# A transformer layer on one core: another TensorE batch order, and two normalisations and one product on GpSimd

### What does this kernel compute?

```python
h = _L0_tok_ref(x, L0_tok_W, L0_tok_b, L0_tok_pos_emb)
h = jnp.concatenate([h, txt], axis=1)
h = h + _L0_attn_ref(_layernorm(h, axis=-1), L0_attn_W_qkv, L0_attn_b_qkv, L0_attn_W_out, L0_attn_b_out)
h = h + _L0_ffn_ref(_layernorm(h, axis=-1), L0_ffn_weight, L0_ffn_ln_gamma, L0_ffn_ln_beta)
...
    x = inputs @ W_qkv + b_qkv
    x = x.reshape(Bv, HEADS, Sv, -1)
    q, k, v = jnp.split(x, 3, axis=-1)
    qk = jnp.einsum('bhse,bhte->bhst', q, k) * scale
    attn = jax.nn.softmax(qk + mask, axis=-1)
    sa = jnp.einsum('bhst,bhte->bhse', attn, v).reshape(Bv, Sv, -1)
    return sa @ W_out + b_out
...
    xn = (x - mu) * jax.lax.rsqrt(var + LN_EPS) * ln_gamma + ln_beta
    gamma = jnp.max(jnp.abs(xn))
    xq = jnp.clip(xn * QB / gamma, -QB + EPS, QB - EPS)
    y = jnp.einsum('bsd,du->bsu', xq, w_q)
```

### What does the change do?

TensorE's order within a step t was: stages of part -1, half the scores, part 0, the other half, part 1, values of t - 2, part 2, turn of t - 1, part 3. It becomes: parts -1 and 0, all scores, values, part 1, turn, parts 2 and 3. PT holds 96 instead of 128 columns for each pair of slots. GpSimd computes z1 (at t = 7 of the iteration before), sa (t = 1) and z2 (t = 6, behind the low parts of q and k), which VectorE computed at t = 0, 2 and 6.

```diff
--- before.py
+++ after.py
@@ -101,7 +101,7 @@
         Sm = [sb(f"Sm{i}", [P, SLOTS, S]) for i in range(2)]
         mx = [sb(f"mx{i}", [P, SLOTS]) for i in range(2)]
         Pr = [sb(f"Pr{i}", [P, SLOTS, SP2]) for i in range(2)]
-        PT = [sb(f"PT{i}", [P, 4, P]) for i in range(2)]
+        PT = [sb(f"PT{i}", [P, 4, 2 * S]) for i in range(2)]
         OT = sb("OT", [P, S, 32])
 
         O = sb("O", [P, S, 32])
@@ -207,28 +207,25 @@
         def pe_iteration(pe, s, par, prev, cur, nxt, emb):
             for t in range(8):
                 pe_stages(pe, s, par, prev, nxt, emb, t, -1)
-                if cur:
-                    pe_scores(pe, s, par, t, 0, prev)
                 pe_stages(pe, s, par, prev, nxt, emb, t, 0)
                 if cur:
-                    pe_scores(pe, s, par, t, 1, prev)
-                pe_stages(pe, s, par, prev, nxt, emb, t, 1)
+                    pe_scores(pe, s, par, t, prev)
                 if u := unit(s, par, t - 2, prev, cur):
                     pe_values(pe, *u)
-                pe_stages(pe, s, par, prev, nxt, emb, t, 2)
+                pe_stages(pe, s, par, prev, nxt, emb, t, 1)
                 if u := unit(s, par, t - 1, prev, cur):
                     pe_turn(pe, *u)
+                pe_stages(pe, s, par, prev, nxt, emb, t, 2)
                 pe_stages(pe, s, par, prev, nxt, emb, t, 3)
 
-        def pe_scores(pe, s, par, t, part, prev):
+        def pe_scores(pe, s, par, t, prev):
 
             c, hh = t % 4, t // 4
-            if part == 0:
-                if t == 0:
-                    pe.wait_ge(qk_t, after(s, 6, 6))
-                if t >= 2 or prev:
-                    pe.wait_ge(s_ev, after(s, 8, t - 1))
-            for slot in range(4 * part, 4 * part + 4):
+            if t == 0:
+                pe.wait_ge(qk_t, after(s, 6, 6))
+            if t >= 2 or prev:
+                pe.wait_ge(s_ev, after(s, 8, t - 1))
+            for slot in range(8):
                 for v in range(2):
                     g = 16 * hh + 2 * slot + v
                     for low in range(2):
@@ -236,8 +233,7 @@
                                               qT16[par][32 * c:32 * c + 32, g * S:(g + 1) * S, 1],
                                               kT16[par][32 * c:32 * c + 32, g * S:(g + 1) * S, 1 - low],
                                               start=(low == 0), stop=(low == 1))
-            if part == 1:
-                mm.then_inc(s_mm, 1)
+            mm.then_inc(s_mm, 1)
 
         def pe_turn(pe, us, up, un):
 
@@ -263,7 +259,7 @@
                     for hu in range(2):
                         mm = nc.tensor.matmul(psO[hu][32 * c:32 * c + D + 1, (2 * kk + v) * S:(2 * kk + v + 1) * S],
                                               vT[up][64 * hu:64 * hu + S, g, :],
-                                              PT[un % 2][64 * hu:64 * hu + S, kk, 64 * v:64 * v + S],
+                                              PT[un % 2][64 * hu:64 * hu + S, kk, S * v:S * v + S],
                                               start=True, stop=True)
             mm.then_inc(o_mm, 1)
 
@@ -398,7 +394,8 @@
                     act.wait_ge(p_mm, after(us, 8, un + 1))
                     if un >= 2 or not (us == 0):
                         act.wait_ge(o_mm, after(us, 8, un - 1))
-                    nc.scalar.activation(PT[un % 2][:], psP[:], ACT.Copy).then_inc(p_ev, 1)
+                    nc.scalar.activation(PT[un % 2][:].rearrange("p k (v s) -> p k v s", v=2),
+                                         psP[:].rearrange("p k (v s) -> p k v s", v=2)[:, :, :, 0:S], ACT.Copy).then_inc(p_ev, 1)
                 if prev and t == 7:
                     act_norm2(act, s - 1, 1)
                 if cur:
@@ -476,6 +473,7 @@
 
 
         def pool_iteration(pool, s, par, prev, cur, nxt, emb):
+            n = s + 1
             for t in range(8):
                 if cur:
 
@@ -491,14 +489,39 @@
                     h = H[:, s + 1:s + 2, :].rearrange("p a (r e) -> p (a r) e", r=R)
                     nc.gpsimd.tensor_tensor(h, h, bo_sb[:].unsqueeze(1).to_broadcast([P, R, E]),
                                             ALU.add).then_inc(h_bias, 1)
+                if prev and t == 1:
+                    pool.wait_ge(o_rc, after(s - 1, 1, 1))
+                    if nxt:
+                        pool.wait_ge(h_mm, after(n, 2, 2))
+                    nc.gpsimd.tensor_tensor(sa[:].rearrange("p r (j e) -> p (r j) e", e=D), O[:, :, 0:D],
+                                            rc.unsqueeze(2).to_broadcast([P, S, D]), ALU.mult).then_inc(o_sa, 1)
                 if prev and t == 5:
 
                     power(pool, s - 1, av2, mv2, ve2, 1.0 + FFN_LN_EPS, FFN_LN_EPS * LN_EPS, pw2, zz2, rs2, r2)
 
                 if nxt and t in (3, 4, 6):
                     pool_low(pool, s + 1, (3, 4, 6).index(t))
+                if prev and t == 6:
+                    pool_norm(pool, s - 1, mv2, rs2, r2, z2, zz2)
                 if emb and t == 4:
                     power1(pool, s + 2)
+                if emb and t == 7:
+                    pool_norm1(pool, s + 2)
+
+        def pool_norm1(pool, s):
+
+            if s >= 1:
+                pool.wait_ge(h_mm, after(s - 1, 2, 2))
+            if s >= 3:
+                pool.wait_ge(c_mm, after(s - 3, 2, 2))
+            pool_norm(pool, s, mv1, rs1, r1, z1, zz1)
+
+        def pool_norm(pool, s, mv, rs, ready, z, done):
+
+            pool.wait_ge(ready, after(s, 1, 1))
+            for r in range(R):
+                nc.gpsimd.tensor_scalar(z[:, r, :].unsqueeze(1), H[:, s:s + 1, r * E:(r + 1) * E], mv[:, r, 0:1],
+                                        rs[:, r:r + 1], ALU.subtract, ALU.mult).then_inc(done, 1)
 
         def pool_low(pool, s, r):
 
@@ -539,13 +562,6 @@
                                                    ALU.mult, ALU.add).then_inc(s_ev, 1)
                     dve.wait_ge(s_ev, after(s, 8, t + 1))
                     nc.vector.tensor_reduce(mx[t % 2][:], Sm[t % 2][:], AX.X, ALU.max).then_inc(s_max, 1)
-                if nxt and t == 0:
-                    dve.wait_ge(r1, after(n, 1, 1))
-                    if not (s == -1):
-                        dve.wait_ge(h_mm, after(s, 2, 2))
-                    for r in range(R):
-                        nc.vector.tensor_scalar(z1[:, r, :].unsqueeze(1), H[:, n:n + 1, r * E:(r + 1) * E], mv1[:, r, 0:1],
-                                                rs1[:, r:r + 1], ALU.subtract, ALU.mult).then_inc(zz1, 1)
                 if emb and t == 0:
                     dve_embed(dve, s + 2, par)
                 if nxt and t == 1:
@@ -557,17 +573,13 @@
                 if prev and t == 1:
 
                     dve.wait_ge(o_ev, after(s - 1, 2, 2))
+                    if s >= 2:
+                        dve.wait_ge(o_sa, after(s - 2, 1, 1))
                     nc.vector.transpose(O[:], OT[:]).then_inc(o_t, 1)
                     dve.wait_ge(o_t, after(s - 1, 1, 1))
                     nc.vector.reciprocal(rc, O[:, :, D]).then_inc(o_rc, 1)
                 if nxt and t == 2:
                     dve_project(dve, n, p, 0, 0)
-                if prev and t == 2:
-                    dve.wait_ge(o_rc, after(s - 1, 1, 1))
-                    if not (s == 1):
-                        dve.wait_ge(c_mm, after(s - 2, 2, 2))
-                    nc.vector.tensor_tensor(sa[:].rearrange("p r (j e) -> p (r j) e", e=D), O[:, :, 0:D],
-                                            rc.unsqueeze(2).to_broadcast([P, S, D]), ALU.mult).then_inc(o_sa, 1)
                 if nxt and t == 2:
                     dve_project(dve, n, p, 0, 1)
                 if prev and t == 2 and not (s < 2):
@@ -591,16 +603,11 @@
                     dve_project(dve, n, p, 2, 1)
                 if prev and t == 5:
                     dve.wait_ge(w_ev, after(s - 1, 3, 3))
+                    if s >= 2:
+                        dve.wait_ge(zz2, after(s - 2, 3, 3))
                     stats(dve, s - 1, st2, mv2, bn2, av2)
                 if nxt and t == 5:
                     dve_turn(dve, n, p, 1)
-                if prev and t == 6:
-                    dve.wait_ge(r2, after(s - 1, 1, 1))
-                    if not (s == 1):
-                        dve.wait_ge(t_mm, after(s - 2, 2, 2))
-                    for r in range(R):
-                        nc.vector.tensor_scalar(z2[:, r, :].unsqueeze(1), H[:, s - 1:s, r * E:(r + 1) * E],
-                                                mv2[:, r, 0:1], rs2[:, r:r + 1], ALU.subtract, ALU.mult).then_inc(zz2, 1)
                 if nxt and t == 7:
                     dve_turn(dve, n, p, 2)
 
@@ -614,6 +621,8 @@
 
             dve.wait_ge(ld_e[par], (s - par) * 24 + 48)
             dve.wait_ge(ld_t[par], (s - par) * 16 + 32)
+            if s >= 1:
+                dve.wait_ge(zz1, after(s - 1, 3, 3))
             stats(dve, s, st1, mv1, bn1, av1)
 
         def dve_embed(dve, s, par):
@@ -743,6 +752,7 @@
                 pool.wait_ge(wq_all, 1)
```

(1 more changed line is left out.)

### Where does the old version spend its time?

How to read it: one execution, slowest core, us unless ns; L and a number is a source line. 1 busy time by engine, 2 the same in 40 slices (tenths; PEclk the granted TensorE clock), 3 DMA queues, 4 the chain that set the end, 5 groups by cost and what they waited for, 6 DMA issues and landing times.

```text
span 702.8 us, 23927 instructions
## 1 busy us (share of the span) xinstructions
PE 575.6 (82%) x10400; PEld 424.6 (60%) x10400; DVE 535.9 (76%) x999; ACT 348.9 (50%) x675; POOL 307.6 (44%) x333
## 2 busy tenths in 40 slices
PE   4374989998989898989898989898999899853554
PEld 3242666676767676767676767676776667642333
DVE  4563678788888888888888888888878877534697
ACT  0131645455555555555555555556564736332562
POOL 0332535354535353636363636363636353200554
PEclk9576999999999999999999999999999896765699
DMA  7101010101010101010101010100000000000133
GB/s 231 55 29 46 2 49 3 47 2 48 3 48 2 48 3 48 2 48 2 49 3 47 3 47 3 47 2 25 3 10 2 3 3 3 2 1 0 78 126 157
DMA packets 11848, 23.29 MB, mean 33 GB/s; under 512 B 2144, under 2 KB 5856, under 8 KB 11744
## 3 DMA queue, kind: packets, MB, share of 16 engines
q1 hardware_dynamic: 11744, 21.77, 9.2%
HBM read 13.37 MB, written 6.29 MB: 28 GB/s over the span
## 4 chain that ended last, share of the span: by engine, by line
DVE 37%; PE 35%; issue 13%; POOL 8%; ACT 4%; DMA 1%; SPq 1%; POOLq 0%; DVEq 0%; ACTq 0%
PE psA L329 6%; PE psO L264 6%; PE psA L304 6%; DVE Sm L537 5%; PE psS L235 5%; DVE qT L649 4%; PE psP L248 4%; DVE z L602 4%; DVE O L560 4%; DVE qkv L639 3%; DVE kT L649 3%; POOL kp L510 3%; DVE mx L541 3%; DVE st L654 2%; PE psC L365 2%
## 5 line engine op out<-in xcount | busy, mean ns | idle before, releaser
L485 POOL TENSOR_TENSOR Pr<-Sm,mx 128x384 f32<-128x384 f32 x128 | 109.7, 858 | 256.9 <-DVE mx L541 249.1
L401 ACT ACTIVATE PT<-psP 128x512 f32<-128x512 f32 x128 | 78.0, 609 | 179.4 <-PE psP L248 179.0
L537 DVE SCALAR_TENSOR_TENSOR Sm<-psS,small,mask 128x384 f32<-128x384 f32 x128 | 76.3, 596 | 80.9 <-PE psS L235 80.9
L329 PE MATMUL psA<-wq,hT 128*128 128x384 f16 x576 | 113.6, 337 | 17.9 <-DVE qkv L639 15.6
L264 PE MATMUL psO<-PT,vT 48*17 48x48 f32 x4096 | 115.9, 209 | 1.9 <-ACT PT L401 1.8
L264 PEld LDWEIGHTS psO<-PT,vT 48*17 48x17 f32 x4096 | 96.4, 97 | 33.0 <-issue 27.1
L248 PE MATMUL psP<-ident,Pr 128*128 128x128 f32 x512 | 87.5, 296 | 8.2 <-ACT Pr L406 8.2
L235 PEld LDWEIGHTS psS<-kT,qT 32*48 32x48 f16 x4096 | 65.8, 98 | 42.0 <-issue 39.6
L235 PE MATMUL psS<-kT,qT 32*48 32x48 f16 x4096 | 82.4, 182 | 1.4 <-DVE kT L649 1.4
L329 PEld LDWEIGHTS psA<-wq,hT 128*128 128x128 f16 x576 | 50.2, 100 | 53.7 <-DVE qkv L639 17.7
L406 ACT ACTIVATE Pr<-Pr 128x384 f32<-128x384 f32 x128 | 66.8, 522 | 15.8 <-POOL Pr L485 15.8
(11 more groups left out here) (97 smaller groups left out, 803.8 us busy)
## 6 DMA issues: line engine op xcount, KB each, us to landing
xp<-x_patches SPq DMA_DIRECT2D x16, 384.0 KB, 3.5
out<-H SPq DMA_DIRECT2D x16, 384.0 KB, 2.3
H<-txt_whole SPq DMA_DIRECT2D x16, 240.0 KB
H<-emb SPq DMA_DIRECT2D x32, 40.0 KB
tw_sb<-tok_w SPq DMA_DIRECT2D x1, 768.0 KB, 5.1
O<-w_qkv SPq DMA_DIRECT2D x1, 768.0 KB, 6.2
H<-emb SPq DMA_DIRECT2D x16, 48.0 KB
bq_sb<-b_qkv SPq DMA_DIRECT2D x1, 384.0 KB, 7.2
```

The costliest lines, as they stand in the source:

```text
L329: mm = nc.tensor.matmul(A_bank(par, 3 + 2 * r + ch)[:, 0:384], hT16[:, hw, k, r * P:(r + 1) * P], wq16[:, ww, k, ch * 384:(ch + 1) * 384], ...
L401: nc.scalar.activation(PT[un % 2][:], psP[:], ACT.Copy).then_inc(p_ev, 1)
L485: nc.gpsimd.tensor_tensor(Pr[t % 2][:, :, 0:S], Sm[t % 2][:], mx[t % 2][:].unsqueeze(2).to_broadcast([P, SLOTS, S]), ALU.subtract).then_in ...
L537: nc.vector.scalar_tensor_tensor(Sm[t % 2][:], psS[t % 2][:, :, 0:S], unscale, mask[:].unsqueeze(1).to_broadcast([P, SLOTS, S]), ALU.mult, ...
```

### How fast was the old version?

| what | value |
|---|---|
| time, median of 3 runs | 704.67 us (698.94 to 710.16) |
| the profiled execution: time, span | 704.63 us, 702.8 us |
| TensorE matmuls busy | 575.6 us, 82% |
| VectorE busy | 535.9 us, 76% |
| ScalarE busy | 348.9 us, 50% |
| GpSimd busy | 307.6 us, 44% |
| mean granted TensorE clock | 0.919 |
| chain that ended last | VectorE 37%, TensorE 35%, issue 13%, GpSimd 8%, ScalarE 4% |

### What was predicted before the run?

The prediction took TensorE and VectorE, taking turns on the chain of waits, to bound the 35.3 us iteration. About 1 us more per iteration, over 15 iterations 15 us, on 704.7 us gave 719 us, between 692 and 742.

### What happened to the run time?

Change in run time: +12.5%.

The changed kernel takes 790.57 us (789.36 to 791.8, 4 runs), the kernel before 705.12 us; the ratio is 1.1245, with a 95% interval of 1.1168 to 1.1322. It is slower by 85 us, well outside the predicted range of 692 to 742.

The account below looks back on a forecast made before the run.

Parts of the forecast that it names:

- slower the likeliest case: Whole kernel: chance 0.48 for slower, 0.32 for within 2%, 0.2 for faster.
- The sum that failed: TensorE loses 2 to 3 us at the iteration's end and regains 1 to 2: about 1 us lost per iteration.
- First term: GpSimd's queue at the iteration's end: each of three z2 scalings estimated at 0.4 to 0.7 us; no row prices it.
- The delay in whole: End of the iteration: z2, behind GpSimd's low parts of q and k, ends near 339, 2.5 to 3 us later.
- Second term: TensorE's clock after its wait for z2: the prediction gives no size for it.
- Third term: VectorE loses 4.9 us of work per iteration, taking away at most about 1.9 us of TensorE's waits; 1 to 2 regained.

### Why was the prediction wrong?

**The main cause.** The change made the kernel slower, 790.6 instead of 705.1 us (ratio 1.1245, 1.1168 to 1.1322), because GpSimd finishes the second normalisation's scaling (z2) too late for TensorE. With z2 alone put back on VectorE the kernel took 708.07 us; with z2 alone moved in the kernel before it took 791.96 us. All the rest, the new batch order, the narrow PT, and the first normalisation's scaling (z1) and the product sa on GpSimd, costs 0.7 us of an iteration that grew by 6.4 us (35.3 to 41.7 us).

**What was right.** The prediction called slower the likeliest case and named the place: the scaling stands behind GpSimd's low parts of q and k, and TensorE waits for it at the end of the iteration. After the change z2 started right where the low parts ended, 2.8 us after the maximum of the seventh unit of attention (unit 6). The prediction's rows put the start 3.1 us later than before (334.33 to 337.44 us), and it is 2.9 us later. With GpSimd told to scale z2 ahead of the low parts, it started 1.9 us sooner behind the maximum and the kernel took 766.34 us, 24 us less.

**The sum that failed.** The prediction added up 2 to 3 us lost by TensorE at the end of the iteration and 1 to 2 us regained elsewhere, about 1 us per iteration. The iteration grew by 6.4 us. Three terms were wrong, and they share the 5.4 us in between: the delay of z2 (4.6 us measured, some 2.1 us more than the middle of the prediction), TensorE's clock (1.2 us, not in the sum) and the gain (0.7 us lost instead of about 1.5 us regained).

**First term: the price of the scaling on GpSimd.** No row priced it. The prediction estimated 0.4 to 0.7 us for 256 elements, below the 0.78 us that GpSimd takes for 256 elements with two tiles as inputs (a subtraction, which the prediction called a product), and gave no reason for the lower figure. It takes 1.22 us: three in a row take 3.65 us, where VectorE needs 1.98 us. The queue in front of it was foreseen rightly, so all of the missing delay is this price. The Trainium skill (GPSIMD Engine Reference, section 4.1, Engine selection) calls GpSimd's elementwise work about 2 times slower than VectorE's with two inputs and roughly line-rate with one. The ratio here is 3.65 / 1.98 = 1.8 with one input tile and two per-partition scalars, and 3.88 / 1.06 = 3.7 in the last supertile, where each engine had the work with the other one all but idle, so the second half of that rule does not hold for this instruction, and the measurement decides. With the work back on VectorE but held until the low parts were done, the kernel took 760.76 us, 30 us less than the changed kernel; 1.7 us per iteration of it, some 24 us, are the slow scaling, and the rest lies behind the loop, where the last z2 alone is 2.8 us shorter.

**The delay in whole.** From unit 6's maximum to the end of z2 it was 1.9 us (VectorE started at once) and is 6.5 us: 4.6 us more, of which 2.9 us are the later start and 1.7 us the longer scaling. The prediction had 2.5 to 3 us in whole. TensorE stood still 4.6 us where it stood 1.2 us before.

**Second term, which was missing: TensorE's clock.** The prediction took every matmul at its old length. After the standstill of 4.6 us the granted clock was 0.55 on average over the next 8 us, and an embedding batch took 2.90 instead of 1.53 us. With 28 idle turns of the identity put into the wait the clock stayed at 1.00 there and the kernel took 778.5 us, 12 us less. Four of six of its iterations ran at full clock and took 40.5 us, 1.2 us less than the 41.7 us of the changed kernel; in the two others the clock fell again, and they took 41.9 us. The same 1.2 us stand in the trace: from z2's turns to the next scores batch it is 3.59 us at full clock and 4.76 us on average in the changed kernel.

**Third term, a gain that was not there.** The prediction credited 1 to 2 us per iteration to VectorE's relief. With z2 back on VectorE, and z1 and sa still on GpSimd, the iteration took 35.9 us against 35.3 us before. The new order moved the values batch out of the space between the turn of the normalised tile and the first projection, so that TensorE waits 0.94 us there for the copy of that tile, hT (0.29 us before) and longer in front of the output projection (2.4 us in 80 us, 1.1 us before). The order alone gave an iteration of 36.3 us, so z1 and sa on GpSimd did bring some 0.4 us, and the order took 1.1 us. In the medians neither shows: 710.44 us with the order alone, 708.07 us with all but z2, beside 708.68 us of the kernel before on the same chip. That does not make them nothing: in the traces the kernel before lost some 3 us in two iterations with a lower clock and 3 to 4 us near the end of its loop, and its last pass took 62.5 us where that of the kernel with all but z2 took 53.4 us with the same code.

**The account.** Per iteration 4.6 us of delay, 1.2 us of clock and 0.7 us of everything else are 6.5 us, against 6.4 us measured. Over the whole loop, from the first z2 to the last, 519.1 us became 602.4 us: 83 us, which is 13 times 6.4 us.

### What carries over to other kernels?

Before an operation moves to an idle engine, follow its result: if the critical engine waits for it, count when it will be done, that is the other engine's queue in front of it and its duration there, and not the busy time that it frees. z1 and sa could move without loss (the iteration was 0.4 us shorter with them on GpSimd); z2 cost 83 us, on an engine that had been busy for 44% of the time. A wait that grows on TensorE can cost more than its own length: here the clock fell behind it, 1.2 us on top of 4.6 us. Compare iterations as well as whole times: here a last pass that the change did not touch differed by 9 us between traces, as much as a real loss of 0.7 us in each iteration. And take a price for an instruction that no row shows from a measurement, or bound it from above by the dearest neighbour, not the cheapest.

### What did the runs show of the hardware?

GpSimd's subtraction and multiplication by two per-partition scalars took 1.22 us for 128x256 float32, more than its subtraction of two 128x256 tiles (0.74 us) and nearly as much as its 128x512 subtraction (1.27 us).

A standstill of TensorE of 2.7 us was followed by the low clock (turns of z2 at 0.90 us), in the run with z2 ahead of the low parts and in the one with VectorE's late scaling; ones of 1.2 us (before) were followed by turns at 0.55 us. But in two iterations of the kernel before the clock fell even so, soon after the first turns (0.62 on average from 124.0 to 128.5 us), and these took 36.8 instead of 35.3 us.

VectorE's own scaling of 3 x 256 elements took 1.98 us where GpSimd worked beside it on the low parts, and 1.62 us where it stood behind them; GpSimd's z1 next to it then took 3.85 instead of 3.64 us. In the last supertile, with GpSimd idle, the same scaling took VectorE 1.06 us.

In the last pass VectorE's clip of 128x768 float32 took 1.91 us when it started 0.14 us behind GpSimd's subtraction (1.64 us) and ended 0.4 us behind its end, and 0.56 us when it started 0.3 us ahead of it; GpSimd's then took 1.78 us. Either order repeated itself from supertile to supertile, at 3.0 and at 2.2 us each. That the two engines slow each other down fits all of this, but was not tested by itself, and what picks the order is open.
